# Softmax maps handed on one by one, and TensorE transposes of the identity into unread banks

**Profile.** The page is one execution under the profiler, slowest core; times in us unless marked ns, Lnnn a source line. Parts: engine busy times, 40 slices in busy tenths (PEclk is TensorE's granted clock), DMA queues, the critical chain, the costliest instruction groups (busy, mean ns, idle before and its releaser), DMA issues. The chain is left out here.

```text
span 434.9 us, 6946 instructions; the slowest of 8 cores (431.1 to 434.9 us)
## 1 busy us (share of the span) xinstructions
PE 341.3 (78%) x2368; PEld 182.1 (42%) x2368; DVE 277.1 (64%) x563; ACT 236.9 (54%) x626; POOL 179.0 (41%) x189
## 2 busy tenths in 40 slices
PE   1859568843788989799888968988477789889995
PEld 1212122210366656666665756764323433233322
DVE  1645876875579778978786987933746454456232
ACT  1343211714589888888878966943113463337340
POOL 1196190431553365979578734994021100110000
PEclk9979968985589999999999998998558999899999
DMA  7991300550137004600370000000000006000700
GB/s 185 357 323 25 131 2 0 161 167 1 35 84 210 2 27 102 202 2 14 100 216 2 2 2 2 2 0 2 0 1 2 0 2 146 0 2 3 163 2 18
DMA packets 12967, 29.27 MB, mean 67 GB/s; under 512 B 3556, under 2 KB 9732, under 8 KB 12420
## 3 DMA queue, kind: packets, MB, share of 16 engines
q1 hardware_dynamic: 12932, 28.83, 23.3%
HBM read 23.66 MB, written 5.16 MB: 66 GB/s over the span
## 5 line engine op out<-in xcount | busy, mean ns | idle before, releaser
L1116 ACT ACTIVATE a_e<-a_s,a_nmx 128x384 f32<-128x384 f32 x192 | 109.9, 588 | 10.4 <-DVE a_nmx L1217 9.8
L1217 DVE TENSOR_REDUCE a_nmx<-a_s 128x2 f32<-128x768 f32 x96 | 91.3, 954 | 22.6 <-PE a_s L947 21.4
L958 PE MATMUL a_t<-w,a_e 128*128 128x128 f32 x576 | 80.5, 278 | 0.3 <-DVE a_dt L1255 0.3
L881 POOL TENSOR_SCALAR a_e<-a_e,a_ratio 128x384 f32<-128x384 f32 x96 | 54.6, 587 | 56.4 <-DVE a_ratio L1227 56.2
L958 PEld LDWEIGHTS a_t<-w,a_e 128*128 128x128 f32 x576 | 70.2, 143 | 9.9 <-issue 1.4
L1845 ACT ACTIVATE k_gl<-k_l 128x768 f32<-128x768 f32 x36 | 29.0, 810 | 30.3 <-PE k_l L1769 30.3
L1116 ACT ACTIVATION_READ_ACCUMULATOR a_e<-a_s,a_nmx 128x1 f32 x192 | 40.6, 212 | 0.0
L947 PE MATMUL a_s<-n_ke,n_qe 96*128 96x384 bf16 x96 | 26.9, 369 | 16.7 <-ACT a_e L1116 11.5
L1769 PE MATMUL k_l<-k_hTr,w 64*128 64x384 f32 x144 | 32.9, 536 | 2.5 <-ACT k_gl L1845 1.5
L947 PE MATMUL a_s<-a_ke,a_qe 96*128 96x384 bf16 x96 | 24.2, 334 | 11.5 <-ACT a_e L1116 11.2
L1778 PE MATMUL k_a<-k_gl,w 128*64 128x384 f32 x144 | 31.4, 520 | 0.0
(11 more groups left out here) (371 smaller groups left out, 610.9 us busy)
## 6 DMA issues: line engine op xcount, KB each, us to landing
w<-pack_dram SPq DMA_DIRECT2D x1, 3478.0 KB, 28.3
n_scratch<-n_parts SPq DMA_DIRECT2D x12, 288.0 KB, 2.9
k_wb<-k_gates SPq DMA_DIRECT2D x8, 384.0 KB, 6.7
n_qe<-n_scratch SPq DMA_DIRECT2D x12, 192.0 KB, 3.8
n_ke<-n_scratch SPq DMA_DIRECT2D x12, 192.0 KB, 3.8
a_qe<-n_scratch SPq DMA_DIRECT2D x12, 192.0 KB, 4.4
a_ke<-n_scratch SPq DMA_DIRECT2D x12, 192.0 KB, 3.8
x_r<-x_dram SPq DMA_DIRECT2D x4, 512.0 KB, 10.5
```

What stands on the lines that cost most here:

```text
L881: pl.tensor_scalar(second, second, ratio[k][:, u:u + 1], 1.0, ALU.mult, ALU.mult).then_inc(s["scaled"], 1)
L958: mm = pe.matmul(t_ps[at % 2][:, 128 * j:128 * j + 128], E[at % RING][:, m, 128 * j:128 * j + 128], W("ident"), start=(m == 0), stop=(m == ...
L1116: a = act.activation(E[at % RING][:, m, :], s_ps[u % 2][:, m, 0:L], ACT.Exp, bias=nmx[:, u % 4, m:m + 1], accum_out=z[n % 2][:, u, m:m + 1])
L1217: v.tensor_reduce(nmx[:, u % 4, :], s_ps[u % 2][:, :, 0:L], AX_X, ALU.max, negate=True).then_inc(s["mx"], 1)
```

**Old kernel.**

| what | before |
|---|---|
| median of 3 runs | 436.56 us (436.08 to 437.32) |
| the profiled execution, time / span of its slowest core | 436.75 us / 434.9 us |
| TensorE (PE) busy | 341.3 us, 78% |
| VectorE (DVE) busy | 277.1 us, 64% |
| ScalarE (ACT) busy | 236.9 us, 54% |
| GpSimd (POOL) busy | 179.0 us, 41% |
| mean granted TensorE clock on the profiled core | 0.907 |

**Task.**

```python
h = tok(x)                      # patch attention, 16 pixels a patch, 8 heads
h = concatenate([h, txt], 1)    # 384 tokens of 64 channels an image
h = h + diff_attention(layernorm(h))
h = h + routed_ffn_0(layernorm(h))
h = h + gated_layer(layernorm(h))
h = h + routed_ffn_1(layernorm(h))

def diff_attention(x):          # 8 heads, each with TWO maps of scores
    dots = einsum('bhid,bhjd->bhij', q, k)      # 2 * 8 maps of 384 x 384
    attn = softmax(dots, axis=-1)
    attn = attn.reshape(b, H, 2, n, n)
    attn = attn[:, :, 0] - lam * attn[:, :, 1]
    out = einsum('bhij,bhjd->bhid', attn, v)
    ...
```

**Change tried.** In the attention stage, the semaphores of scores, maxima and exponentials count maps and no longer units. VectorE reduces each map in an instruction of its own; each exponential waits for the maximum of its map alone, and the scores of a map wait for the exponential of the same map two units before. In all three stages TensorE gets `keep_busy` calls: runs of transposes of the 128 x 128 identity into banks, or parts of banks, that nobody reads. About 300 such transposes are added in all.

```diff
+                def keep_busy(count, scores_read=0):
+                    wait_for(pe, s["s1"], scores_read)
+                    for _ in range(count):
+                        pe.transpose(sps[:, 0:128], W("ident"), W("ident"))
...
                 def queries(m):
+                    keep_busy((14, 8)[m], m)
                     pe.wait_ge(s["qn"], m + 1)
...
                 def output(n):
+                    keep_busy((8, 22)[n], n + 1)
                     pe.wait_ge(s["rp"], n + 1)
...
+                                keep_busy(10, n + 1)
                             pe.wait_ge(s["p2"], n + 1)
                         else:
+                            if not last:
+                                keep_busy((0, 0, 10, 12)[pair])
...
                 queries(0)
+                keep_busy(22)
                 scores(0)
...
                 output(1)
+                keep_busy(28)
...
             @block.tensor
             def _(pe):
+                def keep_busy(count, bank=1):
+                    for _ in range(count):
+                        pe.transpose(t_ps[bank][:, 384:512], W("ident"), W("ident"))
+
                 def scores(at):
...
-                    pe.wait_ge(s["ex"], at + 1)
                     for m in range(2):
-                        mm = pe.matmul(s_ps[u % 2][:, m, 0:L], ...)
-                    mm.then_inc(s["s_ps"], 1)
+                        pe.wait_ge(s["ex"], 2 * at + m + 1)
+                        pe.matmul(s_ps[u % 2][:, m, 0:L], ...).then_inc(s["s_ps"], 1)
...
                         at = U * n + u
+                        if at < LAG_T:
+                            keep_busy(14 if at == 0 else 7)
                         if at + 2 < B * U:
...
                         if t:
+                            if at == 2:
+                                keep_busy(14)
                             next_task(t[0], t[1], n + t[2])
...
+                copied(pe, end - 2)
+                keep_busy(12, 0)
                 outputs(B * G - 1)
...
                 first_ffn(7)
+                keep_busy(32)
                 next_task("ft", 0, n)
                 next_task("ft", 1, n)
                 next_task("op", 0, n)
+                keep_busy(12)
...
                 def exps(at):
-                    act.wait_ge(s["mx"], at + 1)
                     wait_for(act, s["t_ps"], at - RING + 1)
                     for m in range(2):
-                        a = act.activation(E[at % RING][:, m, :], ...)
-                    a.then_inc(s["ex"], 1)
+                        act.wait_ge(s["mx"], 2 * at + m + 1)
+                        act.activation(E[at % RING][:, m, :], ...).then_inc(s["ex"], 1)
...
                 def maxima(at):
-                    v.wait_ge(s["s_ps"], at + 1)
-                    v.tensor_reduce(nmx[:, u % 4, :], s_ps[u % 2][:, :, 0:L], AX_X, ALU.max, negate=True).then_inc(s["mx"], 1)
+                    for m in range(2):
+                        v.wait_ge(s["s_ps"], 2 * at + m + 1)
+                        v.tensor_reduce(nmx[:, u % 4, m:m + 1], s_ps[u % 2][:, m, 0:L], AX_X, ALU.max, negate=True).then_inc(s["mx"], 1)
...
+                BUSY = {("f_pick", 0): 8, ("f_l3", 0): 8, ("g_norm", 0): 18, ("f_l20", 1): 8, ("x1", 0): 0, ("g_norm", 1): 16}
                 for step, n in ORDER:
                     stage, _, part = step.partition("_")
+                    if (step, n) in BUSY:
+                        if n > 0 and step == "g_norm":
+                            pe.wait_ge(s["o_used"], O_AT["f_out", n, 0] + 1)
+                            keep_busy(BUSY[step, n], o_ps)
+                        else:
+                            keep_busy(BUSY[step, n], a_ps[0])
```

More of the change, by code:

```diff
@@ L944, in scores @@
                     ic, hd = u // HEADS, u % HEADS
-                    pe.wait_ge(s["ex"], at + 1)
                     for m in range(2):
-                        mm = pe.matmul(s_ps[u % 2][:, m, 0:L], qe[n % 2][:, 2 * hd + m, 128 * ic:128 * ic + 128], ke[n % 2][:, 2 * hd + m, :],
-                                       start=True, stop=True)
-                    mm.then_inc(s["s_ps"], 1)
+                        pe.wait_ge(s["ex"], 2 * at + m + 1)
+                        pe.matmul(s_ps[u % 2][:, m, 0:L], qe[n % 2][:, 2 * hd + m, 128 * ic:128 * ic + 128], ke[n % 2][:, 2 * hd + m, :],
+                                  start=True, stop=True).then_inc(s["s_ps"], 1)
                 def transposed_sum(at):
@@ L1032, in first_ffn @@
                     if i < 2:
-                        pe.wait_ge(s["ex"], B * U + 1 + i)
+                        pe.wait_ge(s["ex"], 2 * (B * U + i) + 2)
                     else:
@@ L1112, in exps @@
                     n, u = at // U, at % U
-                    act.wait_ge(s["mx"], at + 1)
                     wait_for(act, s["t_ps"], at - RING + 1)
                     for m in range(2):
-                        a = act.activation(E[at % RING][:, m, :], s_ps[u % 2][:, m, 0:L], ACT.Exp, bias=nmx[:, u % 4, m:m + 1],
-                                           accum_out=z[n % 2][:, u, m:m + 1])
-                    a.then_inc(s["ex"], 1)
+                        act.wait_ge(s["mx"], 2 * at + m + 1)
+                        act.activation(E[at % RING][:, m, :], s_ps[u % 2][:, m, 0:L], ACT.Exp, bias=nmx[:, u % 4, m:m + 1],
+                                       accum_out=z[n % 2][:, u, m:m + 1]).then_inc(s["ex"], 1)
                 def copy(at):
@@ L1165, in first_ffn @@
                         act.activation(hidden["h2"][:, 2], bank[:, :, 0:L], ACT.Relu, bias=W("sb2")).then_inc(s["f_used"], 1)
-                act.sem_inc(s["ex"], 2)
+                act.sem_inc(s["ex"], 4)
                 act.sem_inc(s["ht"], 1)
@@ L1222, in ratios @@
                     k, units = n % 2, slice(u, u + count)
-                    v.wait_ge(s["ex"], at + count + 2)
+                    v.wait_ge(s["ex"], 2 * (at + count) + 4)
                     v.reciprocal(rz[k][:, units, :], z[k][:, units, :]).then_inc(s["rz"], 1)
@@ L1663, in to_tokens, with keep_busy @@
                     mm.then_inc(s["o_ps"], 1)
+                def keep_busy(count, bank):
+                    for _ in range(count):
+                        pe.transpose(bank[:, L:512], W("ident"), W("ident"))
+                BUSY = {("f_pick", 0): 8, ("f_l3", 0): 8, ("g_norm", 0): 18, ("f_l20", 1): 8, ("x1", 0): 0, ("g_norm", 1): 16}
                 for step, n in ORDER:
                     stage, _, part = step.partition("_")
+                    if (step, n) in BUSY:
[4 more added lines that the diff above has]
+                            keep_busy(BUSY[step, n], a_ps[0])
                     if part == "norm":
```

**After the run.** Change in run time: -3.5%.

| what | after |
|---|---|
| median of 4 runs | 421.1 us (419.77 to 422.02), beside 436.32 us before |
| ratio to the kernel before | 0.9646, 95% interval 0.9609 to 0.9683 |
| span of the slowest core | 418.4 us |
| PE / DVE / ACT / POOL busy | 362.2 / 283.6 / 236.1 / 179.3 us |
| mean granted clock of that core | 0.973 |

What follows compares the result with a forecast made beforehand. In mid-attention no engine is idle for long; the hand-over idles ScalarE, and half clock slows TensorE elsewhere. 436.6 - 5 (hand-over) - 6 (clock) + 2 (late transposes) = 427.6 us; predicted 427.5 us, range 419 to 436 us.

Steps and rivals of the forecast that it cites:

- term for the hand-over: Attention stage: handing on by maps was to win back about half of ScalarE's 9.8 us wait for maxima, 5 us.
- the term for the clock: Stretches at half clock: added transposes raise the clock, 6 us gained on the path, less 2 us for late transposes.
- two estimates: Half-clock stretches, about 81 us: some 25 us is TensorE work, shortening by 11 us; 6 us of this on the path.
- VectorE's price: Attention stage: two maxima of about 1.1 us for one of 0.95 add 0.14 us to 96 units, 14 us in all.
- the 2 us of late transposes: Of the roughly 300 added transposes, some 42 us, most fall into idle time; those running late are charged 2 us.
- The strongest way to a slower kernel: Attention stage: VectorE sets the pace, 8 us show, transposes overrun their gaps; 443 us. Chance of slower by over 0.3%: 0.09.

Runs made afterwards that it cites:

- run 28: No follow-up run: the words are a verb and a count, in TensorE "had run 28 transposes alone" from 92.15 to 95.4 us in the kernel after.

**Why the prediction was right in direction and short in size.**

The main cause of the gain is the hand-over by maps. With the maps alone the kernel took 427.5 us, 8.9 us less than before; with the transposes alone 429.9 us, 6.5 us less; together they gave 15.2 us, so they add. The forecast gain was 9 us. The step that failed is its term for the hand-over, 5 us for 8.9 us; the term for the clock, 4 us for 6.5 us, rests on two estimates that were both wrong and offset each other.

- **The hand-over was mis-sized: 5 us were forecast, 8.9 us measured.** The forecast took the 9.8 us that ScalarE waited for maxima as all there was to win, and gave half of it. That wait did fall by about half, to 5.5 us. But it is a small part of what ScalarE was idle: with whole units, between the first transposed sum and the last exponential, ScalarE was idle for 26.7 of 163.4 us and waited for maxima in only 7.3 us of that. The chain of a unit runs round through three engines, and the same change shortened the way back, which the forecast named but gave no term: TensorE starts the scores of the first map while the second exponential still runs. In the stretch from first transposed sum to last exponential the way forward alone (a maximum for each map, scores waiting for both exponentials) gave 3.5 us, the way back alone 1.9 us, and both 6.9 us. TensorE's waits for exponentials fell there from 18.8 to 9.7 us and VectorE's for scores from 19.4 to 8.0 us.
- **VectorE's price was mis-sized: 14 us were forecast, 4.9 us measured.** The forecast took two separate instructions of 0.55 us for one of 0.95 us. Two maxima that run back to back overlap: in the kernel after, 93 of the 96 pairs did so and a pair took 1.02 us, and 192 of them 96.2 us of busy time after 91.3 us. The row that shows a pair, from the timeline of the kernel after:

```profile
169.82 1.02 DVE L1242 TENSOR_REDUCE a_nmx<-a_s 128x1 f32<-128x384 f32 x2
```

The fixed cost of the second maximum is thus 0.05 to 0.07 us (4.9 us over 96 units; 1.02 less the 0.954 us of one over both maps). The Trainium skill, "Vector Engine (DVE) Microarchitecture Reference", section 5.2, puts it at about 75 ns an instruction once queued, and each column at 1.0417 ns. The trace is near both: 50 to 70 ns, and 404 ns more (954 less 550) for 384 more elements, 1.05 ns each.

- **The clock was right in kind, and its size came within 2.5 us by luck: 6 less 2 us were forecast, 6.5 us net measured.** The forecast put 25 us of TensorE work into the 81 us at half clock, let it shorten by 11 us, and put over half of that on the path. The trace of the kernel before shows TensorE busy for 56 of these 81 us. The windows here (us, busy us of PE, PEld, DVE, ACT, POOL, granted clock, DMA share, GB/s) are its two longest stretches at half clock, and the last line is the sum over all nine:

```profile
94.90:122.20 27.30, 15.61 (x44) 7.13 (x44) 14.99 (x33) 12.70 (x41) 7.32 (x14) 0.50 0.12 37
...
306.50:327.00 20.50, 13.15 (x47) 6.51 (x47) 10.88 (x37) 3.09 (x8) 3.07 (x8) 0.50 0.00 0
...
sum 80.70, PE 56.46 PEld 23.95 DVE 43.95 ACT 24.71 POOL 27.84; mean PE 6.27 PEld 2.66 DVE 4.88 ACT 2.75 POOL 3.09
```

With the transposes alone TensorE was busy with its own work for 321.4 us after 344.1 us (medians of the cores, the added transposes left out), so it shortened by 22.7 us and not by 11 us. The kernel took 6.5 us less. Even with the 2 us of late transposes added back, well under half of the 22.7 us reached the time, as the rest fell where TensorE did not set the pace. TensorE's work was underrated by half and its share on the path overrated, and the two errors offset. With the whole change the time at half clock fell from 91.0 to 22.9 us (medians of the cores; 81 to 23 us on the profiled ones). The gain came where TensorE set the pace: with the maps already handed on one by one, adding the transposes took 4.0 us from the token stage and 2.3 us from the last output projections of attention.
- **That some transposes would run late was right, and so was about the size of the 2 us charged.** The border from the last output projection of the attention stage to the first matmul that spreads routing weights grew from 4.4 to 6.3 us, and 1.3 us of that went when the transposes of the attention block were left out. The last 12 of these took 2.77 us at half clock and were what the block ended on. What the other 0.6 us is was not tried apart.
- **The strongest way to a slower kernel, VectorE setting the pace of the attention stage, did not come.** VectorE was idle for 20.2 of the 155.7 us from the first transposed sum to the last exponential, after 32.1 of 163.4 us with whole units. The 443 us given for it do not add up either: 436.6 plus the 8 us that were to show make 444.6 us, and nothing is said of what else would be lost or kept.
- **One gain was passed on only in part.** The patch stage ended 2.2 us earlier, but the first exponential followed it by 7.8 us after 7.0 us: the first scores wait for the loads of queries and keys in both kernels, 5.0 us before and 2.5 us after the change, there behind 28 added transposes. The rows are the first scores, before and then after the change:

```profile
100.44 1.44 PE L947 MATMUL a_s<-n_ke,n_qe 96*128 96x384 bf16 x4 [5.01 <-SPq L847]
```

```profile
97.87 0.81 PE L965 MATMUL a_s<-n_ke,n_qe 96*128 96x384 bf16 x4 [2.50 <-SPq L860]
```

**What to carry to other kernels.**

When several engines pass a buffer round and none is busy all the time, look for hand-overs that are coarser than the work: a count for each half costs one more instruction's fixed part, here 0.05 to 0.07 us, and shortens the ring both ways, so add up the waits of all engines in the ring and look at how long each is idle, and not only at one engine's wait for one other. The Trainium skill, "Perfetto Trace Analysis", section "Optimizing Scalar/DVE Operations", says it for these two engines: where they aren't saturated but cause bubbles on others, "breaking up instructions may allow work to be completed sooner"; the trace agrees, with 6.9 us less in a stretch of 162.6 us.

Work that keeps TensorE's clock up pays where matmuls that were at half clock set the pace, not by the time for which the clock was low or by how busy TensorE was in it. Put no such work last before a barrier, where it is itself what the next stage waits for.

**What the runs showed of the hardware that was not expected.**

A run of little but transposes brought the clock back. In the kernel after, from 98.5 us on TensorE ran 14 transposes of the identity and two score matmuls, and as 7 more transposes began at 102 us the granted clock rose: it was 0.50 from 100 to 102 us and 0.98 from 102 to 104 us. Before that, from 92.15 to 95.4 us, TensorE had run 28 transposes alone and the clock stayed at 1.00, as the first of these windows of the kernel after shows for its first 2 us; in the second it fell to 0.50, after 2.5 us in which TensorE waited.

```profile
92.00:94.00 2.00, 2.00 (x20) 2.00 (x20) 0.85 (x2) 0.00 (x0) 0.00 (x0) 1.00 0.46 131
...
98.00:100.00 2.00, 2.00 (x12) 1.81 (x11) 1.73 (x9) 0.50 (x2) 0.58 (x3) 0.67 0.02 4
```

The Trainium skill, "TensorE: Matmul & The Clock Gate", Part 4, "PE-mode transpose", says that the full clock does not engage for transposes; here the measurement differs, and it decides: with the transposes of the attention block left out, the score matmuls still there, and all else equal, the clock of the profiled core stayed at 0.50 until 120 us.
